# A fused cross-attention, self-attention and routed-expert block: the start and the passage between its two stages reordered

**Profile.** One profiled execution on the slowest core, in us unless ns is written; L12 is line 12 of the kernel. 1 busy time (PEld: TensorE's weight loads), 2 busy tenths in 40 slices (PEclk: granted clock), 3 DMA queues, 4 the chain that ended last, 5 costly groups with the idle time before them and its releaser, 6 DMA issues.

```text
span 823.6 us, 20494 instructions
## 1 busy us (share of the span) xinstructions
PE 788.4 (96%) x7831; PEld 519.6 (63%) x7831; DVE 539.9 (66%) x1161; ACT 396.0 (48%) x647; POOL 142.6 (17%) x380
## 2 busy tenths in 40 slices
PE   5899999999999999999889999999999999999995
PEld 3456666666665666565437767667777766677763
DVE  2265666665566656656776777757788777777880
ACT  2343333333333333334426666656666766766670
POOL 2211123333222223311220000001101010011110
PEclk9999999999999999999999999999999999999999
DMA  9999665566555655555259999949999999999930
GB/s 349 386 352 378 251 252 212 203 235 247 217 211 193 242 218 191 228 216 235 72 193 337 375 384 384 366 169 365 349 379 374 369 389 360 389 350 366 388 131 13
DMA packets 46661, 232.99 MB, mean 283 GB/s; under 512 B 9030, under 2 KB 9158, under 8 KB 22035
## 3 DMA queue, kind: packets, MB, share of 16 engines
q1 hardware_dynamic: 42770, 223.36, 72.0%
q0 software_dynamic: 3840, 8.93, 2.8%
HBM read 219.12 MB, written 16.84 MB: 286 GB/s over the span
## 4 chain that ended last, share of the span: by engine, by line
PE 76%; POOL 7%; DVE 6%; issue 5%; ACT 2%; DMA 2%; POOLq 1%; DVEq 0%; SPq 0%; ACTq 0%
PE out_fc_ps L710 13%; PE scores_ps L539 7%; PE out_fc_ps L509 5%; PE out_fc_ps L511 5%; PE out_fc_ps L510 5%; PE q_routing_ps L509 4%; PE q_routing_ps L511 4%; PE q_routing_ps L510 4%; PE k_self_scores_ps L511 4%; PE k_self_scores_ps L510 4%; PE k_self_scores_ps L509 4%; PE u_att_ps L622 3%; PE out_fc_ps L607 2%; PE transposes_a_ps L518 2%; PE u_att_ps L509 2%
## 5 line engine op out<-in xcount | busy, mean ns | idle before, releaser
L880 DVE SCALAR_TENSOR_TENSOR ions_then_split_chunks<-raw_weights,ions_then_split_chunks 128x2048 f16<-128x2048 f32 x64 | 145.4, 2285 | 57.7 <-ACT ions_then_split_chunks L837 57.3
L837 ACT ACTIVATE ions_then_split_chunks<-raw_weights 128x2048 f16<-128x2048 f32 x64 | 120.3, 1934 | 0.0
L509 PE MATMUL q_routing_ps<-ctions_then_expert_tiles,ions_then_split_chunks 128*128 128x128 f16 x512 | 87.8, 220 | 0.0
L510 PE MATMUL q_routing_ps<-ctions_then_expert_tiles,ions_then_split_chunks 128*128 128x128 f16 x512 | 87.7, 219 | 0.0
L511 PE MATMUL q_routing_ps<-ctions_then_expert_tiles,ions_then_split_chunks 128*128 128x128 f16 x512 | 87.7, 219 | 0.0
L880 DVE SCALAR_TENSOR_TENSOR text_then_split_chunks<-ntext_then_raw_weights,text_then_split_chunks 128x2048 f16<-128x2048 f32 x32 | 72.8, 2288 | 7.1 <-ACT text_then_split_chunks L837 7.1
L1191 POOL DMA_INDIRECT out<-ctions_then_expert_tiles x16 | 27.9, 1746 | 280.4 <-DVE ctions_then_expert_tiles L1123 165.6
L856 ACT ACTIVATE ctions_then_expert_tiles<-q_routing_ps,ctions_then_expert_tiles 128x128 f32<-128x128 f32 x128 | 37.4, 398 | 76.2 <-PE q_routing_ps L511 76.2
L856 ACT ACTIVATE ctions_then_expert_tiles<-k_self_scores_ps,ctions_then_expert_tiles 128x128 f32<-128x128 f32 x128 | 36.9, 382 | 56.2 <-PE k_self_scores_ps L511 56.2
L837 ACT ACTIVATE text_then_split_chunks<-ntext_then_raw_weights 128x2048 f16<-128x2048 f32 x32 | 61.3, 1935 | 0.0
L710 PE MATMUL out_fc_ps<-ntext_then_raw_weights,ctions_then_expert_tiles 128*128 128x512 f32 x128 | 56.3, 592 | 0.0
(11 more groups left out here) (208 smaller groups left out, 2174.3 us busy)
## 6 DMA issues: line engine op xcount, KB each, us to landing
raw_weights<-w SPq DMA_DIRECT2D x64, 1024.0 KB, 7.1
ntext_then_raw_weights<-w SPq DMA_DIRECT2D x48, 1024.0 KB, 7.0
ntext_then_raw_weights<-ctx_tr SPq DMA_DIRECT2D x16, 1024.0 KB, 6.7
ntext_then_raw_weights<-ctx SPq DMA_DIRECT2D x16, 1024.0 KB, 6.8
text_then_split_chunks<-ctx_tr SPq DMA_DIRECT2D x16, 1024.0 KB, 6.7
text_then_split_chunks<-ctx SPq DMA_DIRECT2D x16, 1024.0 KB, 6.8
text_then_split_chunks<-w SPq DMA_DIRECT2D x16, 1024.0 KB, 10.0
slot_table<-rows_for_slots SPq DMA_DIRECT2D x16, 258.0 KB, 10.8
```

Of the source, the lines that this page charges most:

```text
L509: pe.matmul(out_ps, left[0], right[0], start=first, stop=False)
L510: pe.matmul(out_ps, left[0], right[1], start=False, stop=False)
L837: act.activation(w_split[kk][:, 0], raw[kk], ACT.Copy, scale=WS).then_inc(w_hi[kk], 1)
L880: dve.scalar_tensor_tensor(out=dst, in0=src, scalar=scale, in1=high, op0=ALU.mult, op1=ALU.subtract).then_inc(done, 1)
```

**Old kernel.**

| what | value |
|---|---|
| median of 3 runs | 825.16 us (823.88 to 825.38) |
| the profiled execution | 825.31 us, its span 823.6 us |
| TensorE busy | 788.4 us, 96% |
| VectorE busy | 539.9 us, 66% |
| ScalarE busy | 396.0 us, 48% |
| DMA, mean | 283 GB/s |
| granted TensorE clock, mean | 0.993 of full speed |

**Reference program.**

```python
def layernorm(x): return (x - mean(x)) / sqrt(var(x) + 1e-5)

def xattn(p, ctx, W, b):                    # ctx: 32 x 512 x 512
    t = ctx @ W.T + b
    a = softmax(p @ t.T) @ ctx
    return relu(a @ W.T + b)

def attn(h, Wq, Wk, fc1_w, fc1_b, fc2_w, fc2_b):
    q, k = rope(bf16(h @ Wq.T)), rope(bf16(h @ Wk.T))
    e = where(causal, exp(q @ k.T / sqrt(512)), 0)
    o = relu(sum(e, -1) @ fc1_w.T + fc1_b)
    return o @ fc2_w.T + fc2_b

def ffn(h, Wg, bg, W1, b1, W2, b2):         # 16 experts, hidden 2048
    score = softmax(h @ Wg + bg)
    gate, idx = max(score), argmax(score)
    # the first 128 tokens of each expert are kept, in order of arrival
    y = relu(buf @ W1[e] + b1[e]) @ W2[e] + b2[e]
    return where(kept, y * gate, 0)

x = x + xattn(layernorm(x), ctx, W, b)
x = x + attn(layernorm(x), ...)
x = x + ffn(layernorm(x), ...)
```

**Modification.** At the start, the first normalisation is computed by VectorE alone instead of VectorE, GpSimd and ScalarE in turn. The constants are loaded ahead of `W_U`, and the second tile's x goes at once into `x_res`, which is free then. `W_U` is split in two halves of columns, each with its own semaphores. The second tile's transposes move into step 0, behind half of its scores. The clock matmuls of the start go from 10, 18 and 16 to 3 (shorter, on the constants), 1 and 2.

At the passage, the last two third-norms are computed by VectorE alone; the placing and the scatter of tile 14 come earlier in the last step; the low halves of five chunks are made later; the rows of the first two experts are loaded from ScalarE's queue; and the order of expert 1's loads changes. The clock matmuls there go from 107 to 91. The fills of the row table leave step 0.

```diff
-RESTS_FIRST = (10, 18, 16)
-RESTS = ((9, 2, 0, 0, 5, 6, 0), (4, 2, 18, 11, 5, 38, 7))
+RESTS_FIRST = (3, 1, 2)
+RESTS = ((9, 2, 0, 0, 4, 4, 0), (4, 2, 18, 6, 5, 34, 3))
...
             sp.dma_start(x_ahead[:], x[0:P, :]).then_inc(x_ahead_in, 16)
+            sp.dma_start(cst[:], consts).then_inc(consts_in, 16)
             load_proj(0)
-            sp.dma_start(cst[:], consts).then_inc(consts_in, 16)
+            sp.dma_start(x_res[:], x[P:2 * P, :]).then_inc(x_second_in, 16)
+            sp.dma_start(b_raw[:], b_col).then_inc(b_in, 16)
             load_ctx_t(0, 0)
...
-                if straight and 0 <= i <= 2:
+                if straight and 1 <= i <= 2:
 
                     sp.wait_ge(begun, 2)
-                    for n in range((0, 4, 10)[i], (4, 10, E * CAP // P)[i]):
+                    for n in range(8 * (i - 1), 8 * i):
                         sp.dma_start(slot_table[n * P:(n + 1) * P, :], fill).then_inc(filled, 16)
...
-            for kk in range(4):
+            sp.wait_ge(att_done, TILES)
+            for kk in NATIVE:
                 load_chunk(1, kk, 1)
-            for n in range(2):
-                sp.wait_ge(scattered[n], 16 * (TILES // 2))
-            for e in range(2):
-                load_rows(e, e)
-                load_b1(e, e)
+            load_chunk(1, 0, 1)
             sp.wait_ge(b2_zero, 1)
             sp.dma_start(b2_raw[0:E, :], b2).then_inc(b2_in, 16)
-            sp.wait_ge(att_done, TILES)
-            for kk in range(4, CHUNKS):
+            for e in range(2):
+                load_b1(e, e)
+            for kk in SPLIT[1:]:
                 load_chunk(1, kk, 1)
...
+                if straight and i == 0:
+                    pe.wait_ge(ln_hat[0], 2)
+                    transpose4(tr_b, hat).then_inc(p_tr, 1)
                 if cur:
                     score_chunks(p, (2, 3)).then_inc(s_done, 1)
                 if ahead:
...
-                    if straight and i == -1:
-                        pe.wait_ge(proj_lo, 1)
                     for hc in range(C):
+                        if straight and i == -1 and hc % 2 == 0:
+                            pe.wait_ge(wu_lo, 1 + hc // 2)
...
             pe.wait_ge(consts_in, 16)
+            for _ in range(RESTS_FIRST[0]):
+                pe.matmul(scores_ps[:, 0:2 * P], ident, cst[:, 0:2 * P], start=True, stop=True)
             pe.wait_ge(ln_hat[0], 1)
             transpose4(tr_b, hat).then_inc(p_tr, 1)
-            pe.wait_ge(p_hi, 1)
-            keep_clock(RESTS_FIRST[0])
...
-                    if not (straight and i == TILES + 1):
+                    if not (straight and i >= TILES):
                         normalise(2, i - 2, row[:, p, 0:D], row[:, p, D:D + 2])
...
-            normalise(0, 0, x_ahead[:], mv[:, 0])
+            def w_u_high(half):
+                n = slice(half * (D // 2), (half + 1) * (D // 2))
+                hi(W_U[:, 0, :, n], proj_raw[0][:, :, n], proj_in[0], 16, wu_hi, scale=WS)
+
+            w_u_high(0)
             hi(flat(p_t, 0), tr_b[:, :], p_tr, 1, p_hi)
-            proj_high(0)
+            w_u_high(1)
...
+            for n in range(2):
+                act.wait_ge(scattered[n], 16 * (TILES // 2))
+            for e in range(2):
+                act.dma_start(e_row[e], slot_table[e * CAP:(e + 1) * CAP, :]).then_inc(e_loaded[e], 16)
             rows_hi(0)
...
             norm_stats(0, 0, x_ahead[:], mv[:, 0])
+            dve.wait_ge(ln_mv[0], 1)
+            rstd_guess(dve, 0, 0, mv[:, 0])
+            rstd_newton(dve, 0, 0)
+            rstd_cubic(dve, 0, 0, mv[:, 0])
+            dve.wait_ge(ln_step[0], RSQRT_STEPS)
+            dve.tensor_scalar(hat[:], x_ahead[:], mv[:, 0, 0:1], mv[:, 0, 1:2], ALU.subtract, ALU.mult
+                              ).then_inc(ln_hat[0], 1)
...
+            def w_u_low(half):
+                n = slice(half * (D // 2), (half + 1) * (D // 2))
+                dve.wait_ge(wu_hi, half + 1)
+                dve.scalar_tensor_tensor(out=W_U[:, 1, :, n], in0=proj_raw[0][:, :, n], scalar=WS, in1=W_U[:, 0, :, n],
+                                         op0=ALU.mult, op1=ALU.subtract).then_inc(wu_lo, 1)
...
                 if starting:
+                    w_u_low(0)
                     lo(flat(p_t, 1), tr_b[:, :], flat(p_t, 0), p_hi, 1, p_lo)
-                    proj_low(0)
+                    dve.wait_ge(x_second_in, 16)
+                    norm_stats(0, 1, x_res[:], mv[:, 0])
+                    w_u_low(1)
...
                 if straight and i == TILES + 1:
-                    chunk_low(0, SPLIT[1])
+                    place(i - 3, q)
...
-                if straight and i == TILES + 1:
-
-                    dve.wait_ge(ln_mv[2], TILES)
-                    rstd_guess(dve, 2, TILES - 1, row[:, p, D:D + 2])
...
+                if back1:
+                    lo(flat(x2_t, 1), tr_b[:, :], flat(x2_t, 0), x2_hi, i, x2_lo)
+                if straight and i >= TILES:
+
+                    dve.wait_ge(ln_mv[2], i - 1)
+                    rstd_guess(dve, 2, i - 2, row[:, p, D:D + 2])
...
-                if straight and i >= TILES:
-
-                    chunk_low(0, SPLIT[0] if i == TILES else SPLIT[2])
+                if straight and i == TILES:
+
+                    chunk_low(0, SPLIT[0])
...
-                    for kk in SPLIT[3:]:
+                    for kk in SPLIT[1:4]:
                         chunk_low(0, kk)
...
             rows_lo(0)
+            for kk in SPLIT[4:]:
+                chunk_low(0, kk)
...
                 if isinstance(i, int) and i == TILES + 1:
-                    pool.wait_ge(x2_done, TILES)
+                    scatter_row(i - 3, *neighbour(k, p, -3))
+                if isinstance(i, int) and i >= TILES:
+                    pool.wait_ge(x2_done, i - 1)
                 if back2:
 
                     pool.dma_start(out[bass.ds((i - 2) * P, P), :], row[:, p, 0:D]).then_inc(base_out[p], 16)
-                if not isinstance(i, int) or i >= 3:
+                if not isinstance(i, int) or 3 <= i <= TILES:
                     scatter_row(i - 3, *neighbour(k, p, -3))
```

More of the change, by code:

```diff
@@ L204, in program @@
         proj_in = [sem(f"proj_in{n}") for n in range(4)]
+        wg_in = sem("wg_in")
+        x_second_in = sem("x_of_second_tile_in")
+        wu_hi, wu_lo = sem("w_u_halves_hi"), sem("w_u_halves_lo")
         proj_hi = sem("proj_hi")
@@ L401, in load_ahead @@
             def load_ahead(t):
-                sp.wait_ge(ln_hat[0], t)
+                sp.wait_ge(ln_hat[0], 1 if isinstance(t, int) and t == 2 else t)
                 sp.dma_start(x_ahead[:], x[bass.ds(t * P, P), :]).then_inc(x_ahead_in, 16)
             sp.dma_start(x_ahead[:], x[0:P, :]).then_inc(x_ahead_in, 16)
+            sp.dma_start(cst[:], consts).then_inc(consts_in, 16)
             load_proj(0)
-            sp.dma_start(cst[:], consts).then_inc(consts_in, 16)
+            sp.dma_start(x_res[:], x[P:2 * P, :]).then_inc(x_second_in, 16)
+            sp.dma_start(b_raw[:], b_col).then_inc(b_in, 16)
             load_ctx_t(0, 0)
-            sp.dma_start(b_raw[:], b_col).then_inc(b_in, 16)
-            sp.dma_start(wg_raw[:], wg.rearrange("(c p) e -> p c e", p=P)).then_inc(b_in, 16)
-            load_ahead(1)
+            sp.dma_start(wg_raw[:], wg.rearrange("(c p) e -> p c e", p=P)).then_inc(wg_in, 16)
+            load_ahead(2)
             def load_smalls():
@@ L431, in step @@
                     after(sp, x1_done, i)
+                    if straight and i == 0:
+                        sp.wait_ge(ln_hat[0], 2)
                     sp.dma_start(x_res[:], x[bass.ds(i * P, P), :]).then_inc(x_res_in, 16)
@@ L450, in step @@
                     load_ctx_t(1, 1)
-                    load_ahead(2)
                 elif ahead2:
@@ L630, in step @@
                     if straight and i == 1:
-                        pe.wait_ge(proj_lo, 3)
+                        pe.wait_ge(proj_lo, 2)
                     project(q_ps, W_Q, range(C)).then_inc(q_done, 1)
@@ L638, in step @@
                     if straight and i == 1:
-                        pe.wait_ge(proj_lo, 4)
+                        pe.wait_ge(proj_lo, 3)
                     project(k_ps, W_K, (0, 1))
@@ L657, in step @@
                     if straight and i == 0:
-                        pe.wait_ge(proj_lo, 2)
+                        pe.wait_ge(proj_lo, 1)
                 for c in range(C):
@@ L661, in step @@
                         mm = three(of_ps[:, :], both(att_t, c, A), both(W_O, c, A), c == 0, c == C - 1)
-                    if ahead2 and c == 0:
+                    if ahead2 and c == 0 and not (straight and i == -1):
                         pe.wait_ge(ln_hat[0], i + 3)
@@ L746, in normalise @@
             def normalise(n, t, source, moments):
-                act.wait_ge(ln_shift[n], t + 1)
+                act.wait_ge(ln_shift[n], t if n == 0 else t + 1)
                 act.activation(hat[:], source, ACT.Identity, bias=minus_mean[:, n:n + 1],
@@ L753, in step @@
```

(52 more changed lines are left out.)

**After the run.** Run time went up by 0.65%.

The changed kernel takes 829.42 us (median of 5 runs, 828.20 to 831.83); the kernel before took 825.11 us beside it. The ratio is 1.0065, with a 95% interval of 1.0042 to 1.0087: slower by 4.3 us, where 812.7 us was forecast.

The account below looks back on a forecast made before the run. TensorE, busy 96% of the span, was taken to bound: what counts is when its useful work begins and how long the passage holds it. Gains of 8 and 6 us, less 1.5 us for DMA, gave 812.7 us, between 806.5 and 819.

Parts of the forecast that it names:

- 8 us at the start: Start: first matmul some 3.5 us earlier plus 4.5 us gained from fewer clock matmuls, together 8 us.
- 6 at the passage: Passage: last scatter near 420 instead of 425.19 us, plus 1 us from fewer clock matmuls: 6 us.
- the first useful matmul: Start: splitting W_U in halves leaves only half of the second step ahead of TensorE; first matmul some 3.5 us earlier.
- near 420: Passage: last scatter waits only for its own routing once tile 14's scatter leaves the chain; starts near 420, not 425.19 us.
- the allowance for DMA: First four slices: DMA, busy nine tenths, feeds an earlier TensorE with little room; 1.5 us taken off the 14 us gain.
- The third norm of tile 14: Passage: its normalised row no longer waits for GpSimd until 402.18 us, helping the last scatter start near 420 us.
- The contrary case: Start and passage: saturated loads delay TensorE, fewer clock matmuls lower the clock; gain lost, 829 us; chance of slower 0.03.

**Why the prediction was wrong.**

The main cause of the measured outcome: the reordering did remove what it was meant to remove, but it added three waits on the same chain, and they took back more than it had won. The prediction allowed 1.5 us for one of them, the DMA at the start, and nothing for the other two; removing all three brought 17.5 us. With each removed alone, the time fell from 829.42 us to 821.96 (weight loads held until the expert's rows had landed), to 823.64 (tile 3's x loaded through ScalarE's queue) and to 825.17 (tile 13's placing ahead of tile 14's norm); with all three removed it was 811.85 us, against 824.51 us for the kernel before.

- **The gain was sized rightly.** The prediction counted 8 us at the start and 6 at the passage, 14 in all. In the kernel with the three waits removed the lead is 9.6 us at tile 2, 8.2 us at tile 15 and 13.8 us at the end, so 5.6 us come from the passage. Of the estimates within, the first useful matmul was to come 3.5 us earlier; in the changed kernel it came 4.2 us earlier, at 10.63 us instead of 14.80. Some of the agreement is luck: two of the three edits put things where they had not been before either (tile 3's x on ScalarE's queue, and more of expert 1's weight loads behind the rows), and the scatter there takes 4.16 us instead of 4.60.
- **That the last scatter came "near 420" is luck.** It began at 420.79 us in the changed kernel, but the forecast of 420 counts the passage's gain alone; with the 8 us of the start, it means 412 us. With the three waits removed it began at 411.80.
- **At the start the step that failed is the allowance for DMA, "I take 1.5 us off".** The prediction saw DMA busy for nine tenths of the first four slices and treated it as a thin supply for everything. What bound was one small load at the end of a long queue: tile 3's 0.26 MB of x was issued at 30.96 us behind more than 4 MB of context and landed at 52.76, while VectorE was ready for it 3.96 us sooner. In the kernel before it had landed 0.3 us ahead of its use, which was there to be read in that trace. Of 8.4 us won by tile 1, 4.9 were gone by tile 2. With that one load on another queue, the wait vanished although the DMA carried as much (387 GB/s from 43 to 64 us, 384 in the changed kernel).
- **At the passage the step that failed is that the last scatter and the row load would keep their lengths.** The prediction reckoned with an earlier start of the scatter only, and so tacitly with the old 4.60 and 2.62 us; for a longer transfer it had no term. Those lengths held for the traffic of then: one 1 MB load issued 0.5 us ahead of the scatter, at 424.69 us, and none between it and the rows. The change makes the low parts of three chunks after the last placing; each one that is done frees a buffer and starts a 1 MB load, from 422.76 us on. The scatter then took 7.30 us and the rows 6.68, and 2.70 + 4.06 = 6.8 us of the passage's gain were lost. With these loads held back, the two took 4.17 and 2.77 us.
- **The third norm of tile 14 was counted only as a gain.** Taking it from GpSimd and ScalarE does free its chain, but in VectorE's order it was put ahead of tile 13's placing (the computation of the slots), whose accumulator bank TensorE's query projection waits for. That wait grew from 1.7 to 4.2 us, and behind it the granted clock was 0.52 from 398 to 400 us. With the placing put ahead again the wait was 1.7 us, the clock stayed full and the kernel took 4.3 us less.
- **The contrary case was half right.** The prediction named late loads at the start and a falling clock as the way to about 829 us, and gave "slower" a chance of 0.03. That its 829 us meets the measured 829.42 is partly luck: it does not hold the longer scatter and row load, nor the placing, which brought 7.5 and 4.3 us. The first half happened. The clock fell too, but mainly as a consequence of the waits: with the clock matmuls put back at their old counts (31 more at the start, 16 at the passage) the mean granted clock rose from 0.982 to 0.989 and the time was 829.08 us, while with the weight loads held the clock at the passage was full without one more of them. What the lower clock itself costs behind the pause is some 1.8 us: from VectorE's use of the rows to the first matmul of expert 0's second layer it takes 12.6 us in the changed kernel and 10.8 with the loads held. The kernel before paid nearly the same, 12.3 us.

What stays open: the trace is of the shortest run, 2.6 us of span longer than before; the median is 4.3 us longer. No trace of the changed kernel shows the other 1.7 us. One place where runs differ is seen in the other traces: the changed start splits `W_U` as soon as its 1 MB load lands, and ScalarE waits for it. That load took 5.9 us in the profiled run, and 7.1 and 7.3 us in the kernels with the loads held and with the placing moved, which have the same start; the first matmul that uses `W_U` came at 10.63, 11.84 and 12.03 us. The kernel before started that split at 10.43 us, long after the load had landed. How much of the 1.7 us this makes is not shown.

**What to carry to other kernels.**

When a change makes an engine arrive earlier, look for every load that it will then wait for, with its moment of issue, its landing and its use: a load that is just in time in the old trace becomes the new wait, however small it is, if it stands behind large ones in its queue. When work is moved later, ask which buffers that work frees and which transfers start at that moment, and whether a short, urgent transfer is due then. A duration of a transfer read from a trace holds for the traffic of that moment only.

**What the runs showed of the hardware.**

Loads of one size took very different times, by what stood ahead of them in their queue. Tile 3's 0.26 MB took 21.8 us behind the context on SyncE's queue and 7.5 us on ScalarE's, issued at nearly the same moment (30.96 and 32.28 us) and at the same DMA rate (393 and 394 GB/s from 20 to 43 us). In the kernel with ScalarE's queue, the loads of x into this tile took 2.7 us in the median; the 15.3 us are tile 4's, again behind context on SyncE's queue:

```profile
x_for_first_norm<-x ACTq DMA_DIRECT2D x1, 256.0 KB, 7.5
```

```profile
DMA to landing us min/median/max: 2.5/2.7/15.3
```

The Trainium skill, page "DMA: Bandwidth & Descriptors", section "Issuing engines are not separate DMA queues", says that transfers started by different engines share the same 16 DMA engines, and that starting them on several engines saves only the time of issuing. The first half agrees with this trace, since the load did not run free of the rest (7.5 us against 2.7). The second half does not hold for a single load that is waited for behind a backlog: there the other queue was worth 5.8 us of the kernel's time. The same page of the Trainium skill, section "Queues, rings and completion order", says that each DMA engine takes turns between the queue rows it has work for, packet by packet. The 7.5 us, between the two extremes, fit that, though no run shows the turns themselves.

But a queue of its own did not protect the expert's rows: they were loaded through ScalarE's queue too, and took 6.68 us while three 1 MB loads ran on SyncE's. With those held they took 2.77 us.

The clock fell during the pause. In windows of the changed kernel (length, busy time of each engine with its instructions, granted clock, DMA share, GB/s) it falls from full speed (2.4 GHz) to half (1.2 GHz) during the 8.8 us in which TensorE stands idle, and stays there until 440 us, well into expert 0's first matmuls, which start at 438.09; from 440 to 442 us it is 0.78:

```profile
430.00:432.00 2.00, 0.00 (x0) 0.00 (x0) 0.00 (x0) 0.00 (x0) 0.00 (x0) 0.66 0.87 328
432.00:434.00 2.00, 0.00 (x0) 0.00 (x0) 0.00 (x0) 0.00 (x0) 0.00 (x0) 0.50 0.91 356
434.00:436.00 2.00, 0.53 (x3) 0.53 (x4) 1.00 (x4) 0.00 (x0) 0.00 (x0) 0.50 0.30 114
436.00:438.00 2.00, 1.86 (x6) 0.61 (x4) 0.75 (x2) 1.11 (x2) 0.00 (x0) 0.50 0.00 0
438.00:440.00 2.00, 1.91 (x19) 1.94 (x20) 1.97 (x4) 0.00 (x0) 0.00 (x0) 0.50 0.00 0
440.00:442.00 2.00, 2.00 (x31) 2.00 (x30) 2.00 (x2) 0.00 (x0) 0.00 (x0) 0.78 0.20 33
```
